# Ids broadcast to all partitions by DMA instead of by products on TensorE, in a DLRM tower kernel

## The chip, the cores and the metric

The kernel runs on one core of a Trainium2 chip. The metric is the device time of one execution in microseconds. The engines have the names of the profile: PE (TensorE matmul), PEld (its weight loads), DVE (VectorE), ACT (ScalarE), POOL (GpSimd) and SP (SyncE, which here only issues transfers). Each engine runs its own instruction list in order; the lists meet at semaphores.

## The reference

For each of 2048 samples 26 rows of 128 floats are looked up, one in each of 26 tables, by the sample's ids. With the sample's dense vector they make 27 vectors. Their 351 pairwise dot products go, with the dense vector twice, through three layers:

```python
e = jnp.stack([tbl_0[ids[:, 0]], ..., tbl_25[ids[:, 25]]], axis=1)
combined = jnp.concatenate([dense_output[:, None, :], e], axis=1)       # 2048 x 27 x 128
interactions = jnp.einsum('bfd,bgd->bfg', combined, combined)
z = jnp.concatenate([dense_output, interactions[:, iu, ju]], axis=1)
h = jnp.concatenate([z, dense_output], axis=1)                          # 2048 x 607
h = jnp.maximum(h @ W_top1 + b_top1, 0.0)                               # 512
h = jnp.maximum(h @ W_top2 + b_top2, 0.0)                               # 256
y = h @ W_top3
```

Ten of the tables have only 1000 or 1250 rows; the others go up to 125000.

## The kernel before

The samples are worked in 8 passes b of 256 (PAIR), two tiles i of 128 each.

**Two ways to look up.** Sixteen tables are gathered: POOL issues one indirect DMA for each table and tile (L271), 32 in a pass, from ids that SP loads into ids_sb. PE then transposes the rows of four tables at a time (`transposes(b, i, g)`, four groups g in a tile) and ACT copies each group into emb_t (`take_slots`). There are two PSUM buffers for the groups, so group g waits until ACT has emptied group g - 2. The ten small tables stay in SBUF instead, split into a high and a low part in fp32r (`hi` by ACT in `table_hi`, `lo` by DVE in `table_lo`), 125 rows to a chunk. For a table u DVE compares the pass's 256 ids with the row numbers, which gives one-hot matrices (`make_onehot`, L452, two halves s to a table, four buffers), and PE multiplies the chunks with them (`unit(b, u)`, 16 products of 256 columns, 20 for the last table). ACT copies the result into emb_t (`take_onehot`). PE may start unit u once unit u - 2 has been taken.

**The ids for the one-hots.** DVE needs each table's 256 ids on all partitions. Before, the ids lie as f16 on ten partitions (ids_f), and PE makes two tables' worth at a time: `spread(b, u)` is two f16 products (L577) of a column of `pick` with ids_f, into the PSUM tensor ids_ps. PE issues it between the two halves of an odd unit, for the next two tables, and the unit 9 of a pass spreads for the next pass. The row numbers row_f lie in SBUF.

**The rest of a pass.** The 27 vectors of a sample are multiplied with themselves (`gram_products`, L625, 128 small products to a group, four groups in a pass), ACT takes the result into `gram`, PE turns it (`turn`, `turn_pairs`), and the first layer (`first_dense`, `first_pairs`), the second (`second`) and the last (on DVE) follow, one pass behind.

**The order.** Each engine's list is written out by hand in a function step(b). On PE a loop step is: units 2 and 3 of pass b; four turns of pass b - 1; units 4 and 5; three turns; units 6 and 7; turn_pairs; the four transpose groups of tile 0; units 8 and 9; then gram products of b, the first layer of b - 1 and tile 1's transposes, interleaved; units 0 and 1 of pass b + 1; the last gram group; `second(b - 1)`. There are six such steps, a last one without units of a next pass, and a tail.

**The head.** SP loads the ten tables one after the other, each in 112 and 13 rows, into space that is used otherwise later (`homes`): six in emb_t, two in the second gather buffer of emb, one in gram, one in pairs. ACT and DVE split them as they land. Nothing may be written to emb_t before the tables there have been split, so ACT's first take waits for that (L350). PE runs the ten units of pass 0 and tile 0's transposes (after unit 5). The first layer's weights for the pairs, w1_raw, go through gram and the second layer's through pairs, so SP issues them only when the tables there are split (L241, L243). ACT and DVE split the weights into high and low parts, and only then, as pairs is needed for a row of ones, PE goes on (L706).

Of the kernel before, what the change touches and what calls it, by code (L numbers as in the profile page):

```python
# [73 lines left out]
IN_EMB_T = 6  # L74
IN_EMB, IN_GRAM, IN_PAIRS = IN_EMB_T + 2, IN_EMB_T + 3, IN_EMB_T + 4
# [10 lines left out]
def build(nc, dense_t, ids, ids_t, tables, w1, w2, b2, w3, y):  # L86
# [7 lines left out]
    with ctx:  # L94
# [9 lines left out]
        dense_sb = sb("dense_sb", [P, B])  # L104
# [3 lines left out]
        ids_f = sb("ids_f", [ONE, B], f16)  # L108
        pick = sb("pick", [ONE, ONE], f16)
        row_i = {c: sb(f"row_i{c}", [P, c], i32) for c in sorted(set(CHUNKS))}  # L110
        row_f = {c: sb(f"row_f{c}", [P, c]) for c in sorted(set(CHUNKS))}
# [14 lines left out]
        dense_in = [top_in[:, 0, a, :] for a in range(2)]  # L126
# [8 lines left out]
        ids_raw = dense_sb[0:ONE, :].bitcast(i32)  # L135
# [12 lines left out]
        ids_ps = ctx.enter_context(nc.psum_tensor("ids_ps", [P, 2, PAIR], f32))  # L148
# [8 lines left out]
        ids_t_ready = sem("ids_t_ready")  # L157
        dense_ready = sem("dense_ready")
        w1_ready = sem("w1_ready")
        w2_ready = sem("w2_ready")  # L160
# [5 lines left out]
        ids_f_made = sem("ids_f_made")  # L166
# [8 lines left out]
        ids_spread = sem("ids_spread")  # L175
# [25 lines left out]
        gather_begun, spread_begun, turn_begun = sem("gather_begun"), sem("spread_begun"), sem("turn_begun")  # L201
# [16 lines left out]
        def _(sp):  # L218
# [7 lines left out]

            load_ids(0, 0)
            for u in range(ONE):
                load_table(u)
                if u == 1:  # L230
                    load_ids(1, 1)
            sp.dma_start(b2_sb[:, :], b2.rearrange("(a n) -> a n", a=1).to_broadcast([P, H2])).then_inc(vectors_ready, 16)
# [3 lines left out]
            sp.dma_start(w1_dense, w1[0:D, :]).then_inc(w1_ready, 16)  # L236
            sp.dma_start(w1_twice[:, :], w1[D + COLUMNS:D + COLUMNS + D, :]).then_inc(w1_ready, 16)

            sp.wait_ge(ids_f_made, 1)
            sp.dma_start(dense_sb[:, :], dense_t).then_inc(dense_ready, 16)  # L240
            sp.wait_ge(lo_made, IN_GRAM)  # L241
# [15 lines left out]
        def _(pool):  # L257
# [18 lines left out]
            for i in range(2):  # L276
# [3 lines left out]
                for g in range(NG):  # L280
                    gather(i, g)
# [527 lines left out]
```

## Time and profile before

| | before |
|---|---|
| median of 3 runs | 428.68 us (427.8 to 429.94) |
| profiled execution | 430.17 us, of which 428.4 span |
| busy: PE, DVE, ACT, POOL | 378.6 (88%), 244.2 (57%), 163.1 (38%), 251.3 (59%) us |
| mean granted PE clock | 0.968 of full |
| DMA | 26.33 MB, mean 61 GB/s |

A row of the instruction groups reads: line, engine, operation, output<-inputs, shapes, count | busy us, mean ns of one | idle us of the engine just before these instructions, and what ended that idle time. Matmuls are pipelined: the time of one counts from its start to its modelled end, so the distance of two starts tells what one costs. The DMA share is the mean busy share of 16 DMA engines.

### The profile page before, as it was taken

What the parts mean: (1) busy time and instruction counts of PE and PEld (TensorE: products, weight loads), DVE (VectorE), ACT (ScalarE), POOL (GpSimd) and SP (SyncE); (2) the same over time, 40 slices, a digit from 0 to 9 for tenths busy, and PEclk for the clock granted to TensorE, in tenths of its full rate; (3) what the DMA queues carried; (4) which work ended last, traced back from release to release, by engine and by line L of the source; (5) the groups of instructions that cost most, each with busy time, mean ns of one, the idle gap of its engine ahead of it and who ended that gap; (6) DMA issues with size and microseconds to landing.
All of it is one profiled execution on the core that took longest, in us unless ns stands there. A gap on an engine that the chain in (4) does not pass through costs nothing.

```text
span 428.4 us, 15116 instructions
## 1 busy us (share of the span) xinstructions
PE 378.6 (88%) x6624; PEld 344.0 (80%) x6624; DVE 244.2 (57%) x280; ACT 163.1 (38%) x434; POOL 251.3 (59%) x266
## 2 busy tenths in 40 slices
PE   0579468899999998999999999999999999999586
PEld 0578357889989897988899888988899899989475
DVE  6698472586168725595178814794278715861122
ACT  3454240454325432362334632352344532452321
POOL 6887577776776377727775477717774577700000
PEclk9989759899999999999999999999999999999889
DMA  8994312211222022202121122202221122100000
GB/s 210 245 296 135 101 41 52 59 51 47 58 53 55 21 54 59 54 22 51 53 58 45 29 58 53 55 17 58 52 58 40 32 54 58 49 15 3 3 2 2
DMA packets 13861, 26.33 MB, mean 61 GB/s; under 512 B 6942, under 2 KB 7710, under 8 KB 13666
## 3 DMA queue, kind: packets, MB, share of 16 engines
q0 software_dynamic: 8192, 16.79, 15.1%
q1 hardware_dynamic: 5592, 8.56, 7.5%
q8 instruction: 53, 0.87, 0.9%
q10 hardware_dynamic: 20, 0.08, 0.1%
q14 instruction: 4, 0.03, 0.0%
HBM read 25.40 MB, written 0.01 MB: 59 GB/s over the span
## 4 chain that ended last, share of the span: by engine, by line
PE 81%; issue 6%; DVE 4%; ACT 4%; DMA 3%; SPq 1%; ACTq 0%
PE oh_ps L596 36%; PE work_ps L625 13%; PE work_ps L681 8%; PE tr_ps L607 6%; PE work_ps L640 6%; PE work_ps L692 6%; PE work_ps L674 3%; PE ids_ps L577 3%; DMA emb_t<-table 3%; DVE onehot L452 3%; ACT emb_t L318 2%; SPq L225 1%; PE work_ps L660 1%; ACT top_in L340 1%; DVE lo L465 1%
## 5 line engine op out<-in xcount | busy, mean ns | idle before, releaser
L271 POOL DMA_INDIRECT emb<-table,ids_sb x256 | 250.2, 977 | 123.5 <-issue 83.7
L452 DVE TENSOR_TENSOR onehot<-ids_ps,row_f 125x1024 fp32r<-125x1024 f32 (+1 forms) x160 | 189.1, 1243 | 77.2 <-PE ids_ps L577 77.2
L596 PE MATMUL oh_ps<-onehot,hi 125*128 125x256 f32 x656 | 172.3, 300 | 15.1 <-ACT emb_t L302 6.1
L596 PE MATMUL oh_ps<-onehot,lo 125*128 125x256 f32 x656 | 164.5, 287 | 0.2 <-issue 0.2
L596 PEld LDWEIGHTS oh_ps<-onehot,hi 125*128 125x128 f32 x656 | 128.4, 196 | 25.4 <-issue 17.1
L596 PEld LDWEIGHTS oh_ps<-onehot,lo 125*128 125x128 f32 x656 | 128.9, 197 | 0.4 <-issue 0.4
L302 ACT ACTIVATE emb_t<-oh_ps 128x256 f32<-128x256 f32 x80 | 49.7, 642 | 109.0 <-PE oh_ps L596 109.0
L625 PE MATMUL work_ps<-emb_t 128*32 128x26 f32 x4096 | 55.3, 197 | 8.8 <-issue 4.5
L625 PEld LDWEIGHTS work_ps<-emb_t 128*32 128x32 f32 x4096 | 46.2, 112 | 19.1 <-issue 12.1
L323 ACT ACTIVATE gram<-work_ps 128x416 f32<-128x416 f32 x32 | 16.6, 518 | 100.6 <-PE work_ps L625 100.6
L607 PE MATMUL tr_ps<-ident,emb 128*128 128x128 f32 x256 | 37.3, 286 | 14.6 <-issue 10.3
L492 DVE SCALAR_TENSOR_TENSOR top_in<-work_ps,top_in 128x512 fp32r<-128x512 f32 x16 | 11.1, 692 | 64.0 <-ACT top_in L345 63.8
L318 ACT ACTIVATE emb_t<-tr_ps 128x512 f32<-128x512 f32 x64 | 42.9, 735 | 8.8 <-PE tr_ps L607 8.7
L607 PEld LDWEIGHTS tr_ps<-ident,emb 128*128 128x128 f32 x256 | 29.1, 146 | 19.0 <-issue 18.3
L681 PE MATMUL work_ps<-top_in,w_hi 118*128 118x256 f32 x192 | 37.5, 286 | 0.0
L681 PEld LDWEIGHTS work_ps<-top_in,w_hi 118*128 118x128 f32 x192 | 30.9, 191 | 0.0
L640 PE MATMUL work_ps<-ident,gram 128*64 128x128 f32 x208 | 27.7, 283 | 0.7 <-ACT gram L323 0.7
L681 PE MATMUL work_ps<-top_in,w_lo 118*128 118x256 f32 x96 | 27.2, 283 | 0.0
L692 PE MATMUL work_ps<-w_hi,top_in 128*128 128x256 f32 x128 | 25.1, 289 | 0.7 <-DVE top_in L492 0.7
L640 PEld LDWEIGHTS work_ps<-ident,gram 128*64 128x64 f32 x208 | 23.6, 138 | 2.6 <-issue 2.0
L331 ACT ACTIVATE pairs<-work_ps 64x4 f32<-64x4 f32 (+12 forms) x196 | 22.6, 218 | 4.0 <-PE work_ps L640 3.3
L692 PEld LDWEIGHTS work_ps<-w_hi,top_in 128*128 128x128 f32 x128 | 20.4, 191 | 1.2 <-DVE top_in L492 0.9
(52 smaller groups left out, 211.0 us busy)
## 6 DMA issues: line engine op xcount, KB each, us to landing
emb<-table,ids_sb POOLq DMA_INDIRECT x256
emb_t<-table SPq DMA_DIRECT2D x6, 448.0 KB
dense_sb<-dense_t SPq DMA_DIRECT2D x1, 1024.0 KB, 21.1
emb<-table SPq DMA_DIRECT2D x2, 448.0 KB
gram<-w SPq DMA_DIRECT2D x1, 708.0 KB
pairs<-table SPq DMA_DIRECT2D x1, 560.0 KB
pairs<-w SPq DMA_DIRECT2D x1, 512.0 KB
gram<-table SPq DMA_DIRECT2D x1, 448.0 KB
```

Of the source, the lines that this page charges most:

```text
L271: pool.indirect_dma_start(emb[:, i, s, :], None, tables[t], bass.IndirectOffsetOnAxis(ap=ids_sb[:, i, t:t + 1], axis=0),).then_inc(gathere ...
L302: act.activation(emb_t[:, :, :, FIRST_ONEHOT + u], oh_ps[u % 2][:, 0, :].rearrange("d (t p) -> d t p", t=2), ACT.Copy)\
L318: act.activation(emb_t[:, i, :, 1 + GROUP * g:1 + GROUP * (g + 1)], tr_ps[g % 2][:, :, :].rearrange("d f p -> d p f"), ACT.Copy).then_inc( ...
L323: act.activation(gram[:, i, u * HALF_QUADS:(u + 1) * HALF_QUADS, :], work_ps[GRAM_BANK].rearrange("r (q g) -> r q g", g=SPAN)[:, :, 0:SIDE ...
L331: last = act.activation(pairs[0:LANES, :, pair_base(g):pair_base(g + 1)], work_ps[TURN_BANK[n]][0:LANES, k * P:(k + 1) * P].rearrange("q ( ...
L452: dve.tensor_tensor(onehot[:, n % ONEHOT_BUFFERS, 0:h, :], ids_ps[0:CHUNK_ROWS, u % 2, :].unsqueeze(1).to_broadcast([CHUNK_ROWS, h, PAIR]) ...
L596: mm = pe.matmul(oh_ps[u % 2][:, 0, :], part[:, CHUNK_BASE[u] + chunk, :], onehot[:, (HALVES * u + s) % ONEHOT_BUFFERS, c, :], start=chunk ...
L607: t = pe.transpose(tr_ps[g % 2][:, k, :], emb[:, i, s, :], ident[:, :])
L625: mm = pe.matmul(work_ps[GRAM_BANK][j * SPAN:(j + 1) * SPAN, q * SPAN:q * SPAN + SIDE], emb_t[:, i, sample, :], emb_t[:, i, sample, 1:SLOT ...
L640: t = pe.transpose(work_ps[TURN_BANK[n]][0:LANES, k * P:(k + 1) * P], gram[:, :, :, g - 1].rearrange("f t q -> f (t q)"), ident[:, :])
L681: mm = pe.matmul(h1_out(n), w1_sb[w][0:KP, k, n * P:(n + 1) * P], pairs_in[x][:, k, :], start=False, stop=k == 2 and n % 2 == 1 and (w, x) ...
L692: mm = pe.matmul(work_ps[H2_BANK][:, t * H2:(t + 1) * H2], h1_in[x][k][:, t * P:(t + 1) * P], w2_sb[w][:, k, :], start=k == 0 and (w, x) = ...
```

## The change

- `spread`, `pick`, ids_f and ids_ps are gone. The ids come as int32 straight into ids_b, on all partitions, by DMAs whose source is broadcast: five in a pass, two tables each, 256 KB written. ACT issues the first, SP the others: those of pass 0 between the table loads, those of later passes in its loop, each when DVE has made the one-hots that used the part before. The row numbers now go to a PSUM tensor, rows_ps, and the one-hot compares ids_b in SBUF with them.
- The dense input is loaded pass by pass (128 KB) instead of at once (1024 KB). put_dense waits for its load, dense_hi and dense_lo of pass b move to step b, and the load of the next pass follows on both.
- Seven tables are housed in emb_t, two in emb, one in pairs, none in gram. So ACT's first take waits for seven splits, and w1_raw is issued with no wait, right after the tables. ACT splits it after the take of unit 3 of pass 0, DVE after the one-hots of unit 6.
- In pass 0 and in each step, tile 0's transposes are split: two groups ahead of unit 8, two behind it (in pass 0: after units 6 and 8).
- The end of the head has another order on PE: gram, unit 0, gram, unit 1 of pass 1, then tile 1's transposes and grams, and the wait for the ones last.

```diff
-        homes += [gram_row, pairs_row]
+        homes.append(pairs_row)
...
+        row_f = {c: rows_ps[:, k, 0:c] for k, c in enumerate(row_i)}
...
+            def spread_ids(b, k):
+                sp.dma_start(ids_b[:, 2 * k:2 * k + 2, :], ids_t[bass.ds(b, 1), 2 * k:2 * k + 2, :].to_broadcast([P, 2, PAIR]))\
+                  .then_inc(ids_b_ready[k], 16)
+
+            def load_dense(b):
+                sp.dma_start(dense_sb[:, :], dense_t[:, bass.ds(b * PAIR, PAIR)]).then_inc(dense_ready, 16)
...
             for u in range(ONE):
                 load_table(u)
-                if u == 1:
+                if u == 3:
                     load_ids(1, 1)
+                if u % 2 and u + 1 < ONE:
+                    spread_ids(0, (u + 1) // 2)
+            load_dense(0)
+            sp.dma_start(w1_raw, w1[D:D + COLUMNS, :].rearrange("(k p) n -> p k n", p=KP)).then_inc(w1_ready, 16)
...
             with sp.Fori(1, STEPS) as b:
-                for i in range(2):
-                    for g in range(NG):
-                        sp.wait_ge(gathered[i][g], b * (16 * GROUP))
-                    load_ids(b * 2 + i, i)
+                for k in range(2):
+                    sp.wait_ge(onehot_ready, b * UNIT_HALVES + ((2 * k + 2) * HALVES - UNIT_HALVES))
+                    spread_ids(b, k)
+                for g in range(NG):
+                    sp.wait_ge(gathered[0][g], b * (16 * GROUP))
+                load_ids(b * 2, 0)
+                for k in range(2, ONE // 2):
+                    sp.wait_ge(onehot_ready, b * UNIT_HALVES + ((2 * k + 2) * HALVES - UNIT_HALVES))
+                    spread_ids(b, k)
+                for g in range(NG):
+                    sp.wait_ge(gathered[1][g], b * (16 * GROUP))
+                load_ids(b * 2 + 1, 1)
+                sp.wait_ge(dense_put, b)
+                sp.wait_ge(dense_lo_made, b)
+                load_dense(b)
...
         def _(act):
-            act.dma_start(ids_raw, ids_t).then_inc(ids_t_ready, 16)
+            act.dma_start(ids_b[:, 0:2, :], ids_t[0:1, 0:2, :].to_broadcast([P, 2, PAIR])).then_inc(ids_b_ready[0], 16)
...
-            for u in range(IN_EMB_T + 1):
+            for u in range(IN_EMB_T):
                 table_hi(u)
             act.wait_ge(lo_made, IN_EMB_T)
             for u in range(ONE):
+                if u + IN_EMB_T < ONE:
+                    table_hi(u + IN_EMB_T)
                 take_onehot(0, u)
-                if u + IN_EMB_T + 1 < ONE:
-                    table_hi(u + IN_EMB_T + 1)
-                if u == 5:
-                    for g in range(NG):
-                        take_slots(0, 0, g)
+                if u == 3:
+                    act.wait_ge(w1_ready, 16)
+                    act.activation(w1_sb[0][0:KP, 0:3, :], w1_raw, ACT.Copy).then_inc(w_hi_made, 1)
+                if u == 6:
+                    take_slots(0, 0, 0)
+                    take_slots(0, 0, 1)
+                if u == 8:
+                    take_slots(0, 0, 2)
+                    take_slots(0, 0, 3)
...
                 dve.tensor_tensor(
                     onehot[:, n % ONEHOT_BUFFERS, 0:h, :],
-                    ids_ps[0:CHUNK_ROWS, u % 2, :].unsqueeze(1).to_broadcast([CHUNK_ROWS, h, PAIR]),
+                    ids_b[0:CHUNK_ROWS, u, :].unsqueeze(1).to_broadcast([CHUNK_ROWS, h, PAIR]),
                     row_f[CHUNKS[u]][0:CHUNK_ROWS, s * h:(s + 1) * h].unsqueeze(2).to_broadcast([CHUNK_ROWS, h, PAIR]),
...
+                if u == 6:
+                    dve.wait_ge(w_hi_made, 1)
+                    dve.tensor_tensor(w1_sb[1][0:KP, 0:3, :], w1_raw, w1_sb[0][0:KP, 0:3, :].bitcast(f32),
+                                      ALU.subtract).then_inc(w_lo_made, 1)
...
-            def unit(b, u, last=False):
+            def unit(b, u):
...
-                    if s == 1:
-                        if u % 2 and u + 1 < ONE:
-                            pe.sem_inc(spread_begun, 1)
-                            spread(b, u + 1)
-                        elif u % 2 and not last:
-                            pe.sem_inc(spread_begun, 1)
-                            spread(b + 1, 0)
...
             pe.wait_ge(pads_made, 1)
+            gram_products(0, 0, 0)
+            unit(1, 0)
+            gram_products(0, 0, 1)
+            unit(1, 1)
+            for g in range(NG):
+                transposes(0, 1, g)
+            gram_products(0, 1, 0)
+            gram_products(0, 1, 1)
             pe.wait_ge(columns_made, 2)
-            transposes(0, 1, 0)
-            transposes(0, 1, 1)
-            gram_products(0, 0, 0)
-            transposes(0, 1, 2)
-            transposes(0, 1, 3)
-            gram_products(0, 0, 1)
-            unit(1, 0)
-            gram_products(0, 1, 0)
-            unit(1, 1)
-            gram_products(0, 1, 1)
...
                 turn_pairs(b - 1)
-                for g in range(NG):
-                    transposes(b, 0, g)
+                transposes(b, 0, 0)
+                transposes(b, 0, 1)
                 unit(b, 8)
-                unit(b, 9, last)
+                transposes(b, 0, 2)
+                transposes(b, 0, 3)
+                unit(b, 9)
```

## Rows read from the trace of the kernel before

**Rows 1.** Table by stages: each engine's busy time (instructions), PE clock, DMA share, GB/s

```profile
200.00:300.00 100.00, 97.21 (x1812) 88.64 (x1811) 56.40 (x63) 37.77 (x110) 64.38 (x69) 1.00 0.19 47
```

**Rows 2.** Chain that ended last: by line, and pieces (start, length)

```profile
by line: PE oh_ps L596 36.3%; PE work_ps L625 12.5%; PE work_ps L681 7.9%; issue 6.4%; PE tr_ps L607 6.1%; PE work_ps L640 5.9%; PE work_ps L692 5.7%; PE work_ps L674 2.8%; PE ids_ps L577 2.8%; DMA emb_t<-table 2.6%; DVE onehot L452 2.6%; A
...
76.13 4.63 PE oh_ps L596 x24
...
124.91 2.88 PE oh_ps L596 x24
...
361.26 2.88 PE oh_ps L596 x24
```

**Rows 3.** Timeline of PE in the head: start, length, instruction [idle time before]

```profile
57.54 1.94 PE L607 MATMUL tr_ps<-ident,emb 128*128 128x128 f32 x8 [10.01 <-issue]
```

**Rows 4.** Timeline of PE around one spread, inside unit 9 of a step

```profile
194.80 0.28 PE L596 MATMUL oh_ps<-onehot,hi 125*128 125x256 f32 x1
194.92 0.28 PE L596 MATMUL oh_ps<-onehot,lo 125*128 125x256 f32 x1
195.13 0.39 PE L577 MATMUL ids_ps<-ids_f,pick 10*128 10x256 f16 x2
195.45 0.39 PE L596 MATMUL oh_ps<-onehot,hi 125*128 125x256 f32 x1
195.67 0.28 PE L596 MATMUL oh_ps<-onehot,lo 125*128 125x256 f32 x1
```

**Rows 5.** Waits: total us, times, longest us

```profile
PE tr_ps L607 <- ACT emb_t L318: 4.2, 9, 0.5
```

**Rows 6.** Groups of instructions by shape, whole execution

```profile
L452 DVE TENSOR_TENSOR onehot<-ids_ps,row_f 125x1024 fp32r<-125x1024 f32 x144 | 166.8, 1217 | 77.2 <-PE ids_ps L577 77.2
...
L625 PE MATMUL work_ps<-emb_t 128*32 128x26 f32 x4096 | 55.3, 197 | 8.8 <-issue 4.5 <-ACT emb_t L318 0.9 <-ACT gram L323 0.6
L302 ACT ACTIVATE emb_t<-oh_ps 128x256 f32<-128x256 f32 x80 | 49.7, 642 | 109.0 <-PE oh_ps L596 109.0
...
L318 ACT ACTIVATE emb_t<-tr_ps 128x512 f32<-128x512 f32 x64 | 42.9, 735 | 8.8 <-PE tr_ps L607 8.7
...
L465 DVE TENSOR_TENSOR lo<-emb_t,hi 125x1024 fp32r<-125x1024 f32 x6 | 7.2, 1221 | 3.5 <-ACT hi L298 3.5
...
L363 ACT ACTIVATE w_hi<-gram 118x1536 fp32r<-118x1536 f32 x1 | 1.5, 1467 | 0.0
...
L441 DVE CAST ids_f<-dense_sb 10x2048 f16<-10x2048 int32 x1 | 1.2, 1215 | 1.4 <-DMA dense_sb<-ids_t 1.4
```

**Rows 7.** Timelines of POOL and ACT in one step

```profile
192.89 0.94 POOL L271 DMA_INDIRECT emb<-table,ids_sb  x1 [7.97 <-PE tr_ps L607]
...
162.40 0.52 ACT L323 ACTIVATE gram<-work_ps 128x416 f32<-128x416 f32 x1 [1.22 <-PE work_ps L625]
...
171.16 0.69 ACT L308 ACTIVATE emb_t<-dense_sb 128x256 f32 x1
```

**Rows 8.** DMA issues: count, KB each, us to landing

```profile
gram<-w SPq DMA_DIRECT2D x1, 708.0 KB
...
ids_sb<-ids SPq DMA_DIRECT2D x16, 13.0 KB, 1.7
```

**Rows 9.** Table by stages, head, for the DMA: last two columns

```profile
20.00:28.00 8.00, 5.78 (x34) 5.41 (x34) 8.00 (x8) 4.70 (x6) 6.48 (x6) 0.79 1.05 252
28.00:30.00 2.00, 1.52 (x12) 1.35 (x11) 2.00 (x3) 1.21 (x2) 1.39 (x3) 1.00 1.06 364
...
44.00:50.00 6.00, 3.26 (x23) 2.63 (x22) 2.75 (x3) 1.65 (x3) 4.52 (x5) 0.93 0.34 97
...
60.00:80.00 20.00, 17.14 (x546) 15.26 (x538) 6.64 (x6) 5.46 (x11) 15.13 (x17) 0.84 0.22 57
```

**Rows 10.** Timelines of ACT and DVE in the head, around the last table and w1_raw

```profile
28.79 1.28 ACT L298 ACTIVATE hi<-pairs 125x1280 fp32r<-125x1280 f32 x1 [1.52 <-DMA pairs<-table]
...
51.63 0.69 DVE L520 TENSOR_TENSOR h<-h,w_twice 128x512 f32<-128x512 f32 x1 [4.66 <-DMA gram<-w]
```

More of the change, by code:

```diff
@@ L71 @@
 SPLIT_PRODUCTS = [(0, 0), (1, 0), (0, 1)]
[L74 to L75 removed]
+IN_EMB_T = 7
 LAST_TURNS_DVE = (1, 3, 5)
@@ L107, in build @@
         onehot = sb("onehot", [CHUNK_ROWS, ONEHOT_BUFFERS, max(HALF), PAIR], f32r)
-        ids_f = sb("ids_f", [ONE, B], f16)
-        pick = sb("pick", [ONE, ONE], f16)
+        ids_b = sb("ids_b", [P, ONE, PAIR], i32)
         row_i = {c: sb(f"row_i{c}", [P, c], i32) for c in sorted(set(CHUNKS))}
-        row_f = {c: sb(f"row_f{c}", [P, c]) for c in sorted(set(CHUNKS))}
         ident = sb("ident", [P, P])
@@ L156, in build @@
         table_ready = [sem(f"table_ready{u}") for u in range(ONE)]
-        ids_t_ready = sem("ids_t_ready")
+        ids_b_ready = [sem(f"ids_b_ready{k}") for k in range(ONE // 2)]
         dense_ready = sem("dense_ready")
         w1_ready = sem("w1_ready")
+        w1_dense_ready = sem("w1_dense_ready")
         w2_ready = sem("w2_ready")
@@ L382, in step @@
                 take_onehot(b, 3)
-                dense_hi(b - 1)
                 for n in range(4):
@@ L402, in step @@
                     take_gram(b, 0, 1)
+                    dense_hi(b)
                     for g in range(NG):
                         take_slots(b, 1, g)
-                    dense_hi(b)
                     take_gram(b, 1, 0)
@@ L417, in step @@
                     take_gram(b, 1, 0)
+                    dense_hi(b)
                     take_gram(b, 1, 1)
@@ L532, in _ @@
             dve.memset(pairs[0:LANES, :, PAIRS + 1:COLUMNS], 0.0).then_inc(columns_made, 1)
-            for u in range(4):
-                make_table(1, u)
+            make_table(1, 2)
+            make_table(1, 3)
             dve.wait_ge(vectors_ready, 2 * 16)
@@ L540, in step @@
                     make_table(b, u)
-                dense_lo(b - 1)
                 make_table(b, 8)
@@ L550, in step @@
                     relu_lo(b - 1, f)
+                dense_lo(b)
                 if not last:
@@ L558, in _ @@
             step(LAST, True)
-            dense_lo(LAST)
             for n in LAST_TURNS_DVE:
@@ L570, in _ @@
         def _(pe):
-            pe.wait_ge(consts_made, len(row_i) + 2)
-            pe.wait_ge(ids_f_made, 1)
-            def spread(b, u):
-                for k in range(2):
-                    mm = pe.matmul(ids_ps[:, k, :], pick[:, u + k:u + k + 1].to_broadcast([ONE, P]),
-                                   ids_f[:, bass.ds(b * PAIR, PAIR)], start=True, stop=True)
-                mm.then_inc(ids_spread, 1)
-            def unit(b, u, last=False):
+            pe.wait_ge(consts_made, len(row_i) + 1)
+            def unit(b, u):
                 if not (isinstance(b, int) and b * ONE + u < 2):
@@ L695, in second @@
                 mm.then_inc(h2_ready, 1)
-            spread(0, 0)
             for u in range(ONE):
@@ L797 @@
                          np.zeros((COLUMNS - PAIRS - 1, H1), w1.dtype), w1[D + PAIRS:]])
-    ids_t = ids[:, ONEHOT_TABLES].reshape(P, TILES, ONE).transpose(2, 1, 0).reshape(ONE, B)
+    ids_t = ids[:, ONEHOT_TABLES].reshape(P, STEPS, 2, ONE).transpose(1, 3, 2, 0).reshape(STEPS, ONE, PAIR)
     dense_t = np.asarray(inputs["r_dense_output"]).reshape(P, TILES, D).transpose(2, 1, 0).reshape(D, B)
```

92 lines of the change are left out of this document (41 added, 51 removed).

## The prediction

> **What bounds the kernel now.** I read the page's first part, which has PE as the busiest engine, and then the table by stages, which shows where it binds. From 200 to 300 us PE is busy 97.2 us of 100 at full clock, while DVE is busy 56, ACT 38, POOL 64 and the DMA engines a fifth of the time [rows 1]: in the steady steps nothing but PE counts, and each microsecond taken from PE's queue is one off the span. The chain of waits agrees, as nearly all of its lines are PE's, and its pieces date the steps by the first product of unit(b, 2): 76.1, 124.9, ... 361.3, so six loop steps of 47.5 us on average, then 67 us for the last step and the tail [rows 2]. The head, up to 76.1 us, is another matter: there PE waits, 10.0 us in one piece [rows 3], for weights that a slow transfer brings.
>
> **The profiled execution** took 430.17 us, 428.4 of it span. The sum below is a difference, made against that execution; the median of the runs shown, 428.68, lies 1.5 us under it, and I subtract from the median.
>
> **1. The id products go (PE, steady).** A spread is two f16 products in the middle of an odd unit. Products inside a unit start 0.12 us apart. Around a spread the last product before it starts at 194.92 and the second one after it at 195.67: 0.75 us for two intervals that otherwise take 0.24 [rows 4]. So one spread costs 0.51 us, more than the two products last, since the first product after the change of type is late too. The same 0.75 stands at the spreads near 175.2 and 186.8. A loop step holds five spreads (units 3, 5, 7, 9 and unit 1 of the next pass), the last step three: 6 x 5 + 3 = 33 on the path, 16.8 us. The chain books only 2.8% of the span for 39 of them, 0.31 us each [rows 2]; with that price they give 10.2 us. I take 0.51, as PE's own start times leave no room for less.
>
> **2. The first tile's four transpose groups are split around unit 8.** Now the third group waits for ACT to empty the first one's PSUM buffer: 0.47 us, nine times in the trace, once in each pass among them [rows 5]. With unit 8 (1.9 us) between the pairs, ACT's 0.74 us per group is hidden [rows 6]. One more change of kind on PE costs some 0.1 (the first product after a spread is followed 0.22 later instead of 0.12 [rows 4]). Seven steps: 7 x 0.37 = 2.6 us.
>
> **3. The one-hots (DVE).** 160 of them, 1.22 us for 125x1024 now with the ids in PSUM and the row numbers in SBUF; after it the other way round, with int32 ids. The trace has no such form. From one side, the split of a table with both operands in SBUF takes 1.22 too; from the other, a cast that reads int32 moves 2048 elements in 1.22 us, so int32 is not slow to read [rows 6]. I take 1.22. The bounds are 0.67 us (the cast's pace) and 2.3 (two cycles for one, as a table would need if it went at half the pace of the one measured). All of it lies beside PE as long as DVE's 24.9 us of one-hots a step and its 5 us of other work stay under 44 us.
>
> **4. New transfers in a step.** Five broadcasts of 256 KB and one dense load of 128 KB replace nothing in the loop: 1.4 MB in 44 us, 32 GB/s on top of 47 at a busy share of 0.19 [rows 1]. That fits. SP issues them in one queue with the id loads, behind waits for one-hots made a step earlier; queued behind each wait are the next id load and the next broadcast, and these are needed half a step later. POOL, whose gathers fill 40 us of a step, now idles 8.0 us for PE's transposes [rows 7]; some 5 remain. put_dense now waits for its load at the top of a step, with all of ACT's takes behind it. The load goes out once dense_lo is done, about 1.4 us after the take of the gram at 162.4, so near 164; the nearest load, 13 KB, lands in 1.7 us [rows 8], and ACT comes to put_dense at 171.2 [rows 7]. Some 4 us of cover; if it went, ACT's turn copies and then PE's turns would be late by the excess. Zero cost. dense_hi in the last step moves ahead of the slots into 3 us in which ACT idles: zero.
>
> **5. The head.** This costs. Two edits act on it. The ids come as five broadcasts of 256 KB among the tables, 1.2 MB more than the one 80 KB load; at 364 GB/s or at the 252 less the gathers' 57 that the table phase shows [rows 9], the last table lands 3.3 to 6.2 us later than 28.8 [rows 10]; I take 4.5. And the gram buffer no longer houses a table, so the 708 KB of w1_raw [rows 8] follow the tables directly, but ACT now waits for them inside the pass over the units (after unit 3), and DVE after unit 6's one-hots. This load is the slow one: while it runs alone with the gathers the DMA moves 97 GB/s against 57 with gathers alone [rows 9], so it gets 40 GB/s and takes 18 us; it ends the wait at 51.6 [rows 10]. Starting at 33.3 instead, it lands at L = 51.
>
> The Trainium skill ("DMA: Bandwidth & Descriptors", section "Why a DMA increments its semaphore by 16 and not by 1") says that a load runs on the largest number of engines up to 16 that divides its slowest dimension, which for 118 rows is 2; the trace agrees, as 40 GB/s beside 364 is about a ninth. With the 27 GiB/s for an engine of that page's specifications it would take, as an estimate, 12.5 us, and the sum would come out near 411.
>
> Units 4 and 5 run without ACT's next takes, unit 6 does not. From L on: w1's high part 1.47, take of unit 4 0.62 [rows 6], unit 6 at half clock 3.4 (16 x 0.21: PE has idled some 10 us, as before 57.5, and eight transposes then took 1.94 [rows 3]), eight transposes 1.9, units 7 and 8 3.8, eight transposes 1.0, unit 9 2.4: L + 14.6. Take and put_dense 1.3, a gram group of 128 products 1.85 (1.73 busy by [rows 6], and a wait to begin); unit(1, 0), whose second half waits for DVE's dense_lo and two one-hots, 2.4; gram 1.85; unit(1, 1) 1.9; tile 1's transposes with four takes of 0.74 one behind the other 3.3; two grams with the take between 4.3; take of gram and of unit 0 1.2. Sum L + 32.7 = 83.7 for the first product of unit(1, 2), against 76.1. The step that followed 76.1 took 48.8 us where the other five took 47.3 in the mean, since PE fell to half clock there; I count half of that as gone, 0.8. Head: +7.6 - 0.8 = +6.8. Pass 0 alone would not need this: without the wait in ACT and DVE, DVE's string of splits and one-hots would end it near 52.5, and unit(1, 2) would start near 71.
>
> **Sum.** -16.8 - 2.6 + 6.8 = -12.6 us: 428.7 - 12.6 = **416 us**; a loop step comes to 47.3 - 2.55 - 0.37 = 44.4.
>
> **Rivals.**
> A. *w1_raw does not hold the first pass* (it lands before ACT asks, near 36 us). Speaks for it: it no longer waits in SP for a split. Against: its pace in the trace. The head then gains 5 to 7 us instead of losing 7: 428.7 - 19.4 - 6.5 = 402.8.
> B. *A spread is worth what the chain books, 0.31 us*: 10.2 instead of 16.8, so 422.7. For: the chain. Against: the start times.
> C. *The changed one-hots bind DVE: slower.* Place: DVE's twenty one-hots a step. Price: from a mean of (44.4 - 5)/20 = 1.97 us they set the step; the 12.6 us are gone when seven steps are 1.8 longer, so from 2.06 us the kernel is slower than before; at 2.3 a step takes 51 us and the kernel about 462. Nothing in rows 6 speaks for it but that the form is absent.
> D. *L comes so late that it eats the gain*: every microsecond of L is one of the end; from L = 64 nothing is left. The broadcasts of one row to 128 partitions would have to run at a third of the pace assumed. About 429.
>
> **Numbers.** The forecast 0.66, with 409 to 422 of its own (L from 48 to 57: the table phase by its two ends, the slow load at 16 to 22 us; a spread at 0.45 to 0.55); A 0.16; B 0.10; C 0.04; D 0.04. No change is taken as within 0.5%, 2.1 us, which is about what a measurement of this kernel can tell. Faster: the forecast, A and most of B, 0.87; same: parts of B and D, 0.06; slower: C, half of D and the end of B, 0.07. The range for 8 of 10 reaches over A's centre and B with a late L: 402 to 425.
>
> **What would show it.** Right: no L577, steps of 44 to 44.8 us from unit(b, 2) to unit(b, 2) with PE above 97% busy; no ACT idle for L318 in the middle of a step; in the head one long idle time of ACT, from about 36 to 51, ended by the load of w1 into gram, PE idle from about 42 to 53, and unit(1, 2) at 80 to 88. One-hots at 1.22 us. Wrong: a step above 45.3 us (then a spread was worth less, or ACT or DVE binds); PE at work through 45 to 52 us (A); one-hots near 2 us (C); POOL without idle time between gathers.

## The result and the profile after

The changed kernel takes 417.08 us (median of 10 runs, 415.71 to 420.47) against 428.13 for the kernel before (10 runs, 425.64 to 430.55): a ratio of 0.9758, 95% interval 0.9719 to 0.9797, so 11.0 us less by the medians. Ratios and their intervals leave out runs in a slower state, over 1.5% above the fastest of their kernel; medians and ranges include them, so that a ratio is not the quotient of two medians. The prediction said 416, with 402 to 425 around it. The profiled execution took 420.86 us, 419.0 of it span, 3.8 over its median; before it was 430.17 and 428.4. Between the two spans lie 9.4 us, and the sums below explain these.

The table by stages from 200 to 300 us, columns as in [rows 1]:

```profile
200.00:300.00 100.00, 98.90 (x1976) 94.64 (x1975) 60.15 (x66) 43.19 (x118) 69.09 (x74) 1.00 0.31 82
```

PE is busier than in [rows 1], 98.9 instead of 97.2, and still the only engine near its limit. The DMA engines move 35 GB/s more, where the prediction expected 32. The chain that ended last, pieces with start and length, as in [rows 2]:

```profile
14.79 38.20 DMA gram<-w
53.01 1.48 ACT w_hi L368
...
65.43 2.41 PE oh_ps L597 x20
...
92.19 6.79 PE oh_ps L597 x32
...
138.55 3.83 PE oh_ps L597 x32
...
355.46 3.83 PE oh_ps L597 x32
```

The last three begin with the first product of unit(b, 2), b = 1, 2 and 7; 32 products are the units 2 and 3 together. Two things are to be seen. The load of w1_raw is now on the chain, and the first step begins at 92.19 instead of 76.13. From there on everything is shorter: five steps from 138.55 to 355.46 take 216.91 us, 43.38 each, where before 124.91 to 361.26 took 236.35, 47.27 each.

| stretch (traces) | before | after | difference | predicted |
|---|---|---|---|---|
| head, to unit(1, 2) | 76.13 | 92.19 | +16.1 | +7.6 |
| first step | 48.78 | 46.36 | -2.4 | -3.7 |
| five steps | 236.35 | 216.91 | -19.4 | -14.6 |
| last step and tail | 67.1 | 63.5 | -3.6 | -1.9 |
| sum | 428.4 | 419.0 | -9.4 | -12.6 |

The total came out near the forecast since two misses of opposite sign met: the steps gained 5.3 us more than predicted, the head lost 8.5 more. That they nearly cancel is luck. The smaller steps of the prediction read thus. The one-hots' group by shape, as in [rows 6]:

```profile
L465 DVE TENSOR_TENSOR onehot<-ids_b,rows_ps 125x1024 fp32r<-125x1024 int32 x144 | 167.3, 1215 | 21.3 <-PE oh_ps L597 16.9 <-DMA ids_b<-ids_t 3.9
```

The waits (total us, times, longest us), PE's over the whole execution as in [rows 5], POOL's from 200 to 300 us, for [rows 7]:

```profile
PE tr_ps L608 <- ACT emb_t L329: 0.9, 2, 0.5
...
POOL emb L280 <- PE tr_ps L608: 11.0, 3, 3.7
```

A one-hot still takes 1.22 us. PE's wait for ACT within the transposes has gone from nine times to two, and not one of those is in a steady step. POOL idles 3.7 us a step for PE's transposes, where the prediction left it some 5.

### The profile page after: what moved, and what is told of

Same layout as the page of the kernel before. It is cut to its first block, busy times and chain, and to the rows that moved or that the text cites. A ratio compares the mean times of both kernels' runs of the same rounds, so it can differ in the third digit from the quotient of the medians.

```text
span 419.0 us, 15049 instructions
## 1 busy us (share of the span) xinstructions
PE 358.9 (86%) x6544; PEld 342.8 (82%) x6544; DVE 243.0 (58%) x279; ACT 163.2 (39%) x434; POOL 246.1 (59%) x264
## 4 chain that ended last, share of the span: by engine, by line
PE 81%; DMA 9%; issue 3%; SPq 3%; ACT 2%; DVE 1%
PE oh_ps L597 37%; PE work_ps L626 13%; DMA gram<-w 9%; PE work_ps L682 8%; PE tr_ps L608 7%; PE work_ps L693 6%; PE work_ps L641 6%; PE work_ps L675 3%; SPq L221 2%; PE work_ps L661 2%; ACT emb_t L329 1%; SPq L228 1%; ACT gram L334 0%; SPq L224 0%; ACT w_hi L368 0%
## 5 line engine op out<-in xcount | busy, mean ns | idle before, releaser
L280 POOL DMA_INDIRECT emb<-table,ids_sb x256 | 245.2, 958 | 125.7 <-issue 86.5
L465 DVE TENSOR_TENSOR onehot<-ids_b,rows_ps 125x1024 fp32r<-125x1024 int32 (+1 forms) x160 | 189.7, 1242 | 22.2 <-PE oh_ps L597 17.8
L597 PE MATMUL oh_ps<-onehot,lo 125*128 125x256 f32 x656 | 168.3, 293 | 0.0
L597 PEld LDWEIGHTS oh_ps<-onehot,hi 125*128 125x128 f32 x656 | 132.7, 202 | 40.4 <-issue 40.0
L597 PEld LDWEIGHTS oh_ps<-onehot,lo 125*128 125x128 f32 x656 | 133.2, 203 | 0.0
L334 ACT ACTIVATE gram<-work_ps 128x416 f32<-128x416 f32 x32 | 16.6, 518 | 97.2 <-PE work_ps L626 97.2
L608 PE MATMUL tr_ps<-ident,emb 128*128 128x128 f32 x256 | 35.2, 280 | 1.0 <-ACT emb_t L329 0.9
L342 ACT ACTIVATE pairs<-work_ps 64x4 f32<-64x4 f32 (+12 forms) x196 | 23.8, 215 | 4.1 <-PE work_ps L641 3.4
```

The source lines that it names most:

```text
L280: pool.indirect_dma_start(emb[:, i, s, :], None, tables[t], bass.IndirectOffsetOnAxis(ap=ids_sb[:, i, t:t + 1], axis=0),).then_inc(gathere ...
L334: act.activation(gram[:, i, u * HALF_QUADS:(u + 1) * HALF_QUADS, :], work_ps[GRAM_BANK].rearrange("r (q g) -> r q g", g=SPAN)[:, :, 0:SIDE ...
L342: last = act.activation(pairs[0:LANES, :, pair_base(g):pair_base(g + 1)], work_ps[TURN_BANK[n]][0:LANES, k * P:(k + 1) * P].rearrange("q ( ...
L465: dve.tensor_tensor(onehot[:, n % ONEHOT_BUFFERS, 0:h, :], ids_b[0:CHUNK_ROWS, u, :].unsqueeze(1).to_broadcast([CHUNK_ROWS, h, PAIR]), row ...
L597: mm = pe.matmul(oh_ps[u % 2][:, 0, :], part[:, CHUNK_BASE[u] + chunk, :], onehot[:, (HALVES * u + s) % ONEHOT_BUFFERS, c, :], start=chunk ...
L608: t = pe.transpose(tr_ps[g % 2][:, k, :], emb[:, i, s, :], ident[:, :])
```

## Experiments

### What the two edits of the step are worth

Undoing the split of the transposes alone:

```
-                take_slots(b, 0, 0)
-                take_slots(b, 0, 1)
+                for g in range(NG):
+                    take_slots(b, 0, g)
                 take_onehot(b, 8)
-                take_slots(b, 0, 2)
-                take_slots(b, 0, 3)
...
-                transposes(b, 0, 0)
-                transposes(b, 0, 1)
+                for g in range(NG):
+                    transposes(b, 0, g)
                 unit(b, 8)
-                transposes(b, 0, 2)
-                transposes(b, 0, 3)
```

> The changed kernel with the first tile's four transpose groups in a row again in the steps (pass 0 as changed). Theory (a wait in the middle costs the wait of 0.47 us and a restart, 0.85 us a step as the steps of the two traces compare): 7 x 0.85 = 6 us more, about 423. Rival (the prediction's 0.37 a step): 2.6 us more, about 419.7.

Measured: 424.22 us (10 runs, 422.64 to 427.05), ratio to before 0.9907, 0.9869 to 0.9944; 7.1 us over the changed kernel by the medians, where the prediction's 0.37 a step gives 2.6. Its chain, at the first products of unit(2, 2) and unit(7, 2):

```profile
137.40 3.83 PE oh_ps L595 x32
359.40 3.83 PE oh_ps L595 x32
```

and its timeline of PE at tile 0's transposes, with the idle time before in brackets:

```profile
196.71 1.09 PE L606 MATMUL tr_ps<-ident,emb 128*128 128x128 f32 x8
198.28 1.21 PE L606 MATMUL tr_ps<-ident,emb 128*128 128x128 f32 x8 [0.47 <-ACT emb_t L329]
```

The steps are (359.40 - 137.40)/5 = 44.40 us, so the split is worth 1.02 a step in these five, 5.1 us. The first step (46.7 against 46.4) and the last with the tail (63.2 against 63.5) don't show it by themselves: the two traces also differ in PE's clock at the start of the first step and in the stops of the last, which a later section describes. For all seven steps 7 x 1.02 = 7.1 us is an estimate from the five. The 0.47 us of idle time are as in the trace of before; the eight transposes behind the wait take 1.21 us, while in the changed kernel, with unit 8 ahead of them, they take 1.04. So the wait costs more than its idle time. Some 0.4 us a step of the 1.02 I can't place.

Putting two products back where the spreads were, of zeros, into the unit's own sum (at all 39 places), once in f16 and once in fp32r:

```
                     pe.wait_ge(onehot_ready, b * UNIT_HALVES + (HALVES * u + s + 1))
+                    if s == 1 and u % 2 and (u < 9 or b < LAST):
+                        spread(b, u)
...
+            def spread(b, u):
+                for k in range(2):
+                    pe.matmul(oh_ps[u % 2][:, 0, :], pick[:, k:k + 1].to_broadcast([ONE, P]), ids_f[:, :], start=False, stop=False)
```

> The changed kernel with two f16 products of zeros at the 39 places where the spreads were, 33 of them in the steps. Theory (a spread costs 0.51 us by the distance of PE's starts): 16.8 us more, about 434. Rival (0.31 us, as the chain books it): 10 us more, about 427.

> The same with products of zeros in fp32r, the type of the products around them, so that PE changes no type. Theory (half of a spread's price is the change of type): 2 x 0.12 us each, 7.9 us more, about 425. Rival (the price is that of the products or of the short weights, not of the type): as with f16, 434.

Measured: f16 440.2 us (4 runs, 438.65 to 441.78), ratio 1.0298, 1.022 to 1.0376; fp32r 445.42 (443.37 to 447.06), ratio 1.0421, 1.0338 to 1.0503. The timeline of PE around one pair of f16 products:

```profile
271.82 0.28 PE L607 MATMUL oh_ps<-onehot,lo 125*128 125x256 f32 x1
272.03 0.39 PE L595 MATMUL oh_ps<-ids_f,pick 10*128 10x256 f16 x2
272.35 0.39 PE L607 MATMUL oh_ps<-onehot,hi 125*128 125x256 f32 x1
272.57 0.28 PE L607 MATMUL oh_ps<-onehot,lo 125*128 125x256 f32 x1
```

and the chain of that kernel at unit(2, 2) and unit(7, 2):

```profile
140.22 2.87 PE oh_ps L607 x24
370.83 2.87 PE oh_ps L607 x24
```

From 271.82 to 272.57 it is 0.75 us again, as in [rows 4], and the step is 230.61/5 = 46.12, 2.74 more than 43.38: 0.55 a pair, where the prediction had 0.51. So the start times were the right price and the chain's 0.31 (rival B) was not. By the medians the products cost 23 us, not 17. Span against span, where the changed kernel's is 3.8 above its median, it is 18.5: -1.1 in the head, 2.8 in the first step, 13.7 in the next five, 3.1 in the last and the tail. The theory that half the price is the change of type is refuted: products of the same type as their neighbours give steps of 46.7 us, 0.67 a pair, not shorter ones. What the price consists of stays open.

The two together, 2.74 + 1.02 = 3.76, make up all but 0.13 of the 3.89 us by which a step became shorter.

### The load that the head waits for

ACT's row of the changed kernel that answers to [rows 10], then the same of the kernel with w1_raw loaded in two parts:

```profile
53.01 1.48 ACT L368 ACTIVATE w_hi<-gram 118x1536 fp32r<-118x1536 f32 x1 [14.16 <-DMA gram<-w]
```

```
-            sp.dma_start(w1_raw, w1[D:D + COLUMNS, :].rearrange("(k p) n -> p k n", p=KP)).then_inc(w1_ready, 16)
+            w1_rows = w1[D:D + COLUMNS, :].rearrange("(k p) n -> p k n", p=KP)
+            for rows in (slice(0, 112), slice(112, KP)):
+                sp.dma_start(w1_raw[rows, :, :], w1_rows[rows, :, :]).then_inc(w1_ready, 16)
```

> The changed kernel with its slow load split, 112 rows and 6 rows instead of 118 in one DMA. Theory (this one load, 38 us from issue to landing, holds the head): it lands soon after the last table, near 38 us instead of 53.0, ACT no longer stands between the takes of units 3 and 4, unit 9 of pass 0 ends near 55 us instead of 67.8 since DVE's splits and one-hots now set the pace, and the time falls from 417 to about 404. Rival (the late tables and DVE hold the head anyway): ACT's wait shrinks but the time falls by less than 4 us, to 413 or more.

Measured: 403.76 us (4 runs, 403.0 to 407.95), ratio 0.9466, 0.9381 to 0.9551: the lowest median of all versions, 13 us ahead of the changed kernel. The same row of ACT in it:

```profile
40.34 1.49 ACT L370 ACTIVATE w_hi<-gram 118x1536 fp32r<-118x1536 f32 x1 [1.79 <-DMA gram<-w]
```

ACT stands 1.79 us instead of 14.16, unit(1, 2) starts at 77.63 instead of 92.19, and the steps stay at 43.6. So by the traces the late load was most of the head's cost, 14.6 of 16.1 us, and the shape of that load its cause. The Trainium skill ("DMA: Bandwidth & Descriptors", section "Why a DMA increments its semaphore by 16 and not by 1"), by which 118 rows run on 2 engines and 112 on 16, agrees with it: the same bytes are there 12.7 us earlier.

The same edit on the kernel before:

> The kernel before with one edit: w1_raw loaded as rows 0:112 and 112:118. Theory: the 10.0 us that PE stands before 57.5 wait for this load; with the load some 14 us earlier the string of DVE's splits and one-hots sets the end of pass 0 instead, and most of the ten go: unit(1, 2) near 67 to 69, 419 to 421 us. The steps stay at 47.3 us, so the changed kernel with the same split, 403.8, would be 16 us ahead instead of the 11 of the pair as given: 6 x 3.9 in steps and 3.6 in the last less what its head still loses. Rival: the wait before 57.5 is ended by something else that comes at the same time (w1's sum, POOL's gathers), and nothing changes: 428.

Measured: 424.44 us (8 runs, 422.83 to 426.51), ratio 0.9903, 0.9863 to 0.9943: less than expected. Unit(1, 2) starts at 71.07 instead of 76.13, and PE still stands 6.03 us where [rows 3] has 10.01. The timeline of DVE in that kernel:

```profile
46.40 0.63 DVE L522 TENSOR_TENSOR h<-h,w_twice 128x512 f32<-128x512 f32 x1
48.57 0.69 DVE L524 TENSOR_TENSOR w_lo<-h,w_hi 128x512 fp32r<-128x512 f32 x1 [1.54 <-ACT w_hi L363]
49.94 1.76 DVE L527 TENSOR_TENSOR w_lo<-gram,w_hi 118x1536 fp32r<-118x1536 f32 x1 [0.67 <-ACT w_hi L365]
51.62 1.22 DVE L530 TENSOR_TENSOR w_lo<-pairs,w_hi 128x1024 fp32r<-128x1024 f32 x1
```

With the load there, the splitting of the weights, from 46.4 to 52.8, still stands between pass 0 and the next transposes. Of the 10.01 us in [rows 3] the load was only the smaller part: 4.0 went with it, near DVE's 4.66 in [rows 10]. The changed kernel puts this splitting among the units; with equal loads it is 424.4 - 403.8 = 20.7 us ahead, not 11.

### Where the row numbers lie

```
+        row_fs = {c: sb(f"row_f{c}", [P, c]) for c in sorted(set(CHUNKS))}
+        row_f = {c: row_fs[c][:, :] for c in row_fs}
...
-        rows_ps = ctx.enter_context(nc.psum_tensor("rows_ps", [P, 2, PAIR], f32))
-        row_f = {c: rows_ps[:, k, 0:c] for k, c in enumerate(row_i)}
```

> The changed kernel with one edit: the row numbers stay in SBUF, so that both operands of a one-hot are read from SBUF. The prediction took 1.22 us for a one-hot whatever its places. Theory (the place makes no difference): 1.22 to 1.24 us for 125x1024, POOL's gathers at 0.96 us as before, 417 us. Rival (the place matters, on DVE or for POOL's gathers that run beside it): one-hots near 2.3 us set the step, 450 us or more; or gathers of over 1.07 us, with which POOL's 40 us a step would pass the step's 43.4, and the step grows with them.

Measured: 433.17 us (4 runs, 432.85 to 439.71), ratio 1.0123, 1.007 to 1.0176: 1.2% over the kernel before, and about 16 us over the changed one. The timelines of DVE and POOL in it, at the same time:

```profile
229.83 14.42 DVE L465 TENSOR_TENSOR onehot<-ids_b,row_f 125x1024 fp32r<-125x1024 int32 x12 [0.28 <-issue]
...
228.62 0.94 POOL L280 DMA_INDIRECT emb<-table,ids_sb  x1 [0.30 <-issue]
229.87 0.95 POOL L280 DMA_INDIRECT emb<-table,ids_sb  x1 [0.30 <-issue]
231.12 1.96 POOL L280 DMA_INDIRECT emb<-table,ids_sb  x1 [0.30 <-issue]
233.38 1.97 POOL L280 DMA_INDIRECT emb<-table,ids_sb  x1 [0.30 <-issue]
```

the gathers' group on its page, busy us and mean ns:

```profile
L280 POOL DMA_INDIRECT emb<-table,ids_sb x256 | 305.4, 1193 | 93.1 <-issue 81.5
```

and the timelines of the changed kernel at the same place of a step:

```profile
227.77 14.36 DVE L465 TENSOR_TENSOR onehot<-ids_b,rows_ps 125x1024 fp32r<-125x1024 int32 x12 [0.43 <-PE oh_ps L597]
...
231.90 0.94 POOL L280 DMA_INDIRECT emb<-table,ids_sb  x1 [0.31 <-issue]
233.15 0.94 POOL L280 DMA_INDIRECT emb<-table,ids_sb  x1 [0.30 <-issue]
```

The one-hot keeps its 1.20 us, but while this row of them runs, from 231.12 to 243.7, five of six gathers take 1.96 to 2.24 us; beside the one-hots of the changed kernel a gather takes 0.94. The mean goes from 0.96 to 1.19; 32 gathers with their pauses of 0.30 then need 47.8 us, more than PE's 43.4, and POOL sets the step: from 200 to 300 us PE is busy only 92.1. The Trainium skill ("GPSIMD Engine Reference", section "Specifications") says that GpSimd shares its SBUF interface with VectorE and that they collide when a DVE instruction has two inputs in SBUF. The trace agrees: in the changed kernel, with one operand in PSUM, the same twelve one-hots run beside gathers of 0.94 us. So moving the row numbers into PSUM is what lets the ids lie in SBUF at no cost.

### The stops in the head

After the load, the largest part of the head's miss lies where PE stands still for nothing that the profile shows. PE of the changed kernel in the two gram groups of tile 1:

```profile
82.16 1.63 PE L626 MATMUL work_ps<-emb_t 128*32 128x26 f32 x113 [0.91 <-ACT emb_t L329]
86.05 0.43 PE L626 MATMUL work_ps<-emb_t 128*32 128x26 f32 x15 [2.26 <-issue]
87.11 1.89 PE L626 MATMUL work_ps<-emb_t 128*32 128x26 f32 x113 [0.63 <-ACT gram L334]
90.60 0.43 PE L626 MATMUL work_ps<-emb_t 128*32 128x26 f32 x15 [1.60 <-issue]
92.19 0.55 PE L597 MATMUL oh_ps<-onehot,hi 125*128 125x256 f32 x1 [1.16 <-issue]
```

Two stops, 2.26 and 1.60 us, each inside a group. The 1.16 us ahead of unit(1, 2) are something else, though the row names no releaser there either: by the code this unit waits until ACT has taken unit(1, 0), and ACT, in the same kernel, takes the gram and then units (1, 0) and (1, 1) just then:

```profile
91.09 0.52 ACT L334 ACTIVATE gram<-work_ps 128x416 f32<-128x416 f32 x1 [4.04 <-PE work_ps L626]
91.50 1.03 ACT L313 ACTIVATE emb_t<-oh_ps 128x256 f32<-128x256 f32 x2
```

One such take lasts 0.65 us in the mean, so the first ends near 92.1. The prediction's sum has this wait, at 1.2 us. The expectations that follow still counted it among the pauses. First I took the cause of the stops to be two gram groups of 128 short products in a row.

```
             gram_products(0, 0, 1)
-            unit(1, 1)
             for g in range(NG):
                 transposes(0, 1, g)
             gram_products(0, 1, 0)
+            unit(1, 1)
             gram_products(0, 1, 1)
```

> The changed kernel with one edit in the head: tile 1's transposes and its first gram group come before unit(1, 1), so that unit(1, 1) stands between the two gram groups of tile 1 and they no longer follow each other. In the trace of the changed kernel PE stands still there with no wait that the profile shows: 2.26, 0.63, 1.60 and 1.16 us around these two groups, some 5 us. Theory: the pauses come from two groups of 128 short products in a row; with a unit of 32 long products between them they go, unit(1, 2) starts near 87 instead of 92.2 and the kernel takes about 412. Rival: the pauses belong to each gram group wherever it stands, or to what precedes the step; then they move with the groups, unit(1, 2) stays near 92 and the time near 417. Either way the loop step stays at 43.4 us.

> The edit of the head's order together with w1_raw loaded as rows 0:112 and 112:118. Theory (the two costs lie one behind the other in the head, the late load and the pauses): 403.8 - 4.8 = 399, with unit(1, 2) near 73 where the split alone has 77.6. Rival (with the load early, other work, DVE's splits and one-hots, sets the end of pass 0 and the head's order matters little): 402 to 404.

> As the last one, and the three later broadcasts of ids among the tables are issued behind tables 6, 7 and 8 instead of 3, 5 and 7. Theory (the tables' landing sets DVE's splits and through them the end of pass 0; the prediction's term of 4.5 us for the last table): tables 4 to 6 land 2 to 3 us earlier, the last at the same time; unit 9 ends 1 to 2 us earlier and the kernel takes about 397.5 where the one before takes 399. Rival (the ids of the later units are then late for their one-hots): DVE waits for ids, same time or 1 to 2 us more.

All three theories fell. The order alone gives 419.03 us (6 runs, 414.75 to 421.16), no different from 417.08. One stop is left, of 1.52 us, behind the first product of unit(1, 1); the 1.41 us ahead of unit(1, 2) end with ACT's take again, and a wait of 2.08 us for ACT ahead of tile 1's last transposes is new. With the split load it is 405.67 (403.69 to 408.99), with the later ids 405.22 (403.34 to 408.06), neither ahead of 403.76. Then the position: in both groups the stop comes after 113 products, 128 products and 128 weight loads apart. So I moved the stream, without other work, on the kernel with the split load:

```
+            for _ in range(56):        # or 104
+                pe.matmul(work_ps[GRAM_BANK][0:SPAN, 0:SIDE], ident[:, 0:SPAN], ident[:, 0:SIDE], start=True, stop=True)
             for u in range(ONE):
                 pe.wait_ge(lo_made, u + 1)
                 unit(0, u)
```

> The kernel with w1_raw loaded as rows 0:112 and 112:118, and 56 products more (of a gram product's form, ident by ident into the gram's PSUM bank, overwritten later) at the very start of PE's stream, where PE waits for the first one-hot anyway. In the traces of the changed kernel and of the one with the split alone, PE stands still in the two gram groups of tile 1 at the same place of its instruction stream, after 113 of 128 products in both groups, 128 products and their 128 weight loads apart, with no wait that the profile shows; a packet of 16 KB of the instruction queue moves within each of these stops or just before. Theory (the supply of PE's own instructions, in blocks of 256): 112 instructions ahead move the place: the groups split after 57 products (x57, x71), with stops of the same 1 to 2 us, and the time stays at 403.8 within 2 us. Rival (something that PE waits for at that place, a data or buffer wait that the profile doesn't show): the split stays at x113, x15.

> As the last one with 104 products at the start instead of 56. Theory: the groups split after 9 products (x9, x119). The first of the two stops then comes close behind PE's own wait for ACT ahead of the group (0.6 to 0.9 us), so that it may shrink by up to that; 402 to 404. Rival: x113, x15 again, as in the kernel without the products.

> The kernel with the split w1_raw load and 104 products ahead of everything, and 24 more of them right ahead of the last step's first gram group. With 104 alone the head gained 4.5 us over the split alone (unit(1, 2) at 73.1 instead of 77.6), but the tail, from the last unit(b, 2), took 67.0 instead of 61.0: PE stood 2.17 us in the first of the last two gram groups, after 123 products, and the granted clock behind it was 0.51. 128 products more in all are 256 instructions. Theory (a stop comes every 256 of PE's instructions, counted from the start of the stream): the tail is again as with the split alone, a whole first group and a stop of 1.2 us in the second after 75 products, clock 1.00, 61 us; the head stays as with 104; 398 to 401 us. Rival (what counts is where the code after the loop lies, or the time since the last block, not the count from the start): 24 products move the stop from 123 to 99 in both groups, or not at all, the clock stays low, and the time stays at 406 to 408.

Measured: 408.36 (4 runs, 408.06 to 409.0), ratio 0.9541, 0.9502 to 0.958, with 56; 407.17 (4 runs, 406.56 to 409.58), ratio 0.953, 0.9479 to 0.958, with 104; 408.69 (6 runs, 406.79 to 415.92), ratio 0.9521, 0.9482 to 0.956, with 104 and 24.

The timeline of PE with 56 products more: these products, and what follows the stop in the second gram group of tile 1 and in the first of the last two groups, in the tail:

```profile
1.50 6.11 PE L702 MATMUL work_ps<-ident 128*32 128x26 f32 x112 [1.50 <-POOL ident L276]
...
70.51 1.97 PE L628 MATMUL work_ps<-emb_t 128*32 128x26 f32 x127 [0.71 <-issue]
...
378.86 0.52 PE L628 MATMUL work_ps<-emb_t 128*32 128x26 f32 x37 [2.28 <-issue]
```

The same with 104, the first of the last two groups whole:

```profile
1.51 8.41 PE L702 MATMUL work_ps<-ident 128*32 128x26 f32 x208 [1.51 <-POOL ident L276]
...
70.33 1.66 PE L628 MATMUL work_ps<-emb_t 128*32 128x26 f32 x95 [0.51 <-issue]
...
374.52 1.23 PE L628 MATMUL work_ps<-emb_t 128*32 128x26 f32 x123 [0.90 <-ACT emb_t L331]
377.92 0.32 PE L628 MATMUL work_ps<-emb_t 128*32 128x26 f32 x5 [2.17 <-issue]
```

and in the table by stages the ten us behind that last stop (PE's clock is the third figure from the end):

```profile
378.00:388.00 10.00, 8.07 (x159) 6.52 (x159) 1.30 (x10) 2.45 (x14) 0.00 (x0) 0.51 0.01 2
```

With 104 and 24, the last two groups and the ten us around them:

```profile
381.24 1.28 PE L631 MATMUL work_ps<-emb_t 128*32 128x26 f32 x128 [0.90 <-ACT emb_t L331]
383.13 0.84 PE L631 MATMUL work_ps<-emb_t 128*32 128x26 f32 x75 [0.61 <-ACT gram L336]
385.17 0.66 PE L631 MATMUL work_ps<-emb_t 128*32 128x26 f32 x53 [1.21 <-issue]
```

```profile
380.00:390.00 10.00, 6.21 (x286) 5.36 (x283) 1.66 (x12) 3.87 (x18) 0.00 (x0) 1.00 0.01 3
```

The places that I had forecast with 56 and 104 are wrong (in the head, not after 57 and 9 products but after 1 and 33), but the rows show why: I had counted the added products wrongly. They stand in the timeline twice, as 112 for 56 and 208 for 104, each with its weight load, and the 24 as 48; a gram product stands there once. With this count the theory gives the place of every stop that was seen. A place comes again after 128 products with their weight loads, so it moves by the number of products ahead, less multiples of 128:

| products shown ahead | head, second group of tile 1 | seen | tail | seen |
|---|---|---|---|---|
| none (split load) | starting point | 113 | starting point | 75 |
| 112 | 113 - 112 = 1 | 1 | 75 - 112 + 128 = 91 | 91 |
| 208 | 113 - 208 + 128 = 33 | 33 | 75 - 208 + 256 = 123 | 123 |
| 208, and 256 in the tail | 33 | no stop | 75 - 256 + 256 = 75 | 75 |

The other order of the head fits too: with the 16 products of unit(1, 1) moved behind the first group, the place lies 113 + 16 = 129 products from its start, behind the first product of that unit. So the place of a stop belongs to PE's instruction stream, comes again after 256 instructions, and is no wait for data: this is shown. That the tail with 24 more came back to 75 was forecast with the wrong count, and came true since 512 is a multiple of 256 as well.

Not every such place shows a stop (none in the first group of tile 1 with 56 or 104). In the changed kernel packets of the instruction queue move at 83.7 and 88.2, and the two stops begin at 83.8 and 89.0. What fetches the instructions, and why a stop takes 0.5 us in one place and 2.3 in another, stays open.

The times that I had forecast are wrong. All three medians lie 3 to 5 us above the split load's 403.76, but their ratios to the kernel before lie within the interval of the split load's (0.9381 to 0.9551), so that a loss is not clear of noise. In the traces, 104 brought unit(1, 2) to 73.14 instead of 77.63. Of these 4.5 us 3.2 lie behind the start of unit 9 and are there with 104 and 24 too (21.5 us from unit 9 to unit(1, 2) instead of 24.8); the rest is not, though both kernels have the same stream up to there. The tail, from unit(7, 2), lost 6.1: 2.1 up to the end of the last gram group and 4.0 behind it, where the granted clock was 0.51. With 24 more the tail took 63.4 us instead of 67.0, 1.5 of it for the products themselves, but the head and the first two steps took 2.9 more and the other steps 0.9.

## Why the prediction was right, and where it was not

1. *Spreads gone*: confirmed, 0.51 predicted, 0.55 by the f16 products put back. The chain's 0.31 would have given 422.7.
2. *Transposes split*: the mechanism was right, the term was too small. 0.37 a step was the idle time less a change of kind; undoing it measured 1.02 in the trace and 7.1 us in the time. In the five steps that is 5 x (1.02 - 0.37) = 3.3 of the 4.8 us that they gained over the forecast. Applied to all seven, as an estimate, it is 4.6 of 5.3. A loop step came to 43.38 us, below the 44 to 44.8 that the prediction named as its sign.
3. *One-hots at 1.22 us*: right, but the bound was set on the wrong engine. Row for row nothing happened to DVE; the danger of an operand's place was to POOL, and no rival named it; only the last of its signs, POOL without idle time, points there. With the row numbers left in SBUF, the step 3 of the prediction would have held and the kernel been slower.
4. *New transfers free*: right in the steps. The broadcast lands in 3.3 us and the dense load in 2.5, where 1.7 was assumed, within the 4 us of cover, and in the trace ACT never waits for it.
5. *The head*: the step that failed, with unit(1, 2) at 92.2 where 83.7 was the sum and 80 to 88 the sign. Its mechanism held up to unit 9: L came at 53.0 (predicted 51), and unit 9 ended at 67.8, L + 14.8 (predicted 14.6). The 2.0 us of L are the tables': the last one's split came at 35.48, 6.7 us later than before, past the upper end of the range given (6.2). From unit 9 to unit(1, 2) the sum had 18.1 us and the trace has 24.3. Of these 6.2, 3.9 are the two stops, for which the sum had no row, though the trace of before has stops of this kind in its own last two gram groups:

```profile
403.32 0.40 PE L625 MATMUL work_ps<-emb_t 128*32 128x26 f32 x25 [2.25 <-issue]
...
406.77 0.57 PE L625 MATMUL work_ps<-emb_t 128*32 128x26 f32 x25 [0.82 <-issue]
```

Another 1.2 are unit(1, 0), which the sum had at 2.4 us and which took 3.6, with its products 0.21 us apart instead of 0.12 (granted clock 0.79 from 67 to 74 us); the remaining 1.1 are spread over this stretch. The credit of 0.8 for the half clock had the wrong sign: units 2 and 3 take 6.79 us at a granted clock of 0.54, and the first step is 3.0 us longer than the later ones, where before it was 1.5. And the 10.0 us in [rows 3] were not all the slow load's: with the load split in the kernel before, 6.0 of them stayed.

The estimate from the Trainium skill's rate for an engine ("DMA: Bandwidth & Descriptors", section "Specifications"), 12.5 us for the load and 411 in all, would have put L near 46. L came at 53.0, some 17.6 us after the last table, which is the pace of 40 GB/s read from [rows 9]. But the load did not run alone there: from 40 to 53 us the DMA engines moved 197 to 230 GB/s, so no run shows what two engines carry by themselves.

Rival A (the load does not hold) fell at L = 53. The split load shows what it would have been worth: 403.8, against the 402.8 that the prediction worked out, though again by two misses, as unit(1, 2) came at 77.6 and not near 71, and the steps were shorter. C and D fell with the steps and with L. Two of their conditions were loosely worked out: half the pace of a one-hot of 1.22 us is 2.4 us, not 2.3, and for an L of 64 the broadcasts would have had to delay the last table by 17.5 us instead of 4.5, a quarter of the pace assumed and not a third.

## What to carry to other kernels

Price an inserted instruction by the start times of its neighbours, and a wait on the bound engine at more than its idle time; test both by putting them back. When a load moves onto the path, look first at its shape: the same bytes in 112 and 6 rows gave more (13 us) than the whole change. When a count is to decide between theories, read it from the trace first: one added product stood there as two. Before moving an operand between PSUM and SBUF, look at who else uses the port, not at the instruction itself.

## What the runs showed of the hardware

- Two operands of a one-hot in SBUF cost DVE nothing and most of the gathers that POOL issues beside it 1.0 us each (1.96 instead of 0.94).
- PE's stops follow its instruction stream: 56 or 104 short products at the very start of the kernel, where PE waits anyway, move the stops to the places that a count of 256 instructions gives. In the traces with 104 the head ended 4.5 us earlier (2.6 in the other kernel with the same head) and the tail took 6.1 us more. So a few us between two versions whose streams differ can be this, and not what was edited.
- A stop of 2.17 us in the tail left the granted clock at 0.51 for the ten us behind it; one of 1.21 left it at 1.00. Units 2 and 3 of pass 1, behind two stops and a wait, ran 32 products in 6.79 us instead of 3.83.
